# 64-token attention: shifting each lane behind its own norm, and clearing the pad behind the last lane

**Trace summary.** How to read it: one execution, slowest core, us unless ns; L and a number is a source line. 1 busy time by engine, 2 the same in 40 slices (tenths; PEclk the granted TensorE clock), 3 DMA queues, 4 the chain that set the end, 5 groups by cost and what they waited for, 6 DMA issues and landing times.

```text
span 2821.2 us, 62773 instructions
## 1 busy us (share of the span) xinstructions
PE 2640.0 (94%) x23748; PEld 1795.2 (64%) x23748; DVE 1943.3 (69%) x5617; ACT 1858.7 (66%) x4392; POOL 1051.2 (37%) x876
## 2 busy tenths in 40 slices
PE   7999999899999998999999997999898997989998
PEld 5665657458888884688888884554455563553554
DVE  5564747488878777789898986774774326765774
ACT  5676767427676671678777875885776416866874
POOL 2322324113333320555555552552453014542551
PEclk9999999999999999999999999999999999999999
DMA  1010000000000001000000003210210002201210
GB/s 56 1 43 1 13 9 1 4 10 2 2 2 2 2 2 56 24 2 2 2 2 2 2 2 114 50 42 8 65 46 12 24 1 72 50 24 34 50 39 16
DMA packets 35278, 63.09 MB, mean 22 GB/s; under 512 B 11526, under 2 KB 15654, under 8 KB 33830
## 3 DMA queue, kind: packets, MB, share of 16 engines
q1 hardware_dynamic: 34982, 59.07, 7.6%
HBM read 23.48 MB, written 1.15 MB: 9 GB/s over the span
## 4 chain that ended last, share of the span: by engine, by line
PE 73%; DVE 12%; ACT 7%; issue 3%; SPq 2%; POOL 1%; DMA 1%; DVEq 0%; ACTq 0%; POOLq 0%
PE bank L804 63%; PE bank L1033 5%; PE bank L1153 3%; SPq L770 2%; PE bank L880 1%; ACT low L1364 1%; DVE low L1709 1%; DVE low L1687 1%; ACT work L1400 1%; ACT work L1303 1%; DVE halves L1702 1%; DMA work<-work 1%; DVE work L1589 1%; ACT bank L1279 1%; ACT squared L1281 1%
## 5 line engine op out<-in xcount | busy, mean ns | idle before, releaser
L1271 ACT ACTIVATE low<-bank 128x512 f32<-128x512 f32 (+3 forms) x512 | 427.7, 945 | 0.0
L804 PE MATMUL bank<-table_keys,halves 128*128 128x512 f32 (+3 forms) x1536 | 417.9, 380 | 1.2 <-ACT low L1364 1.0
L1364 ACT ACTIVATE low<-bank,low 128x512 f32<-128x512 f32 (+23 forms) x384 | 227.2, 592 | 248.9 <-DVE low L1709 244.9
L804 PE MATMUL bank<-work 128*64 128x128 f32 (+6 forms) x4192 | 344.9, 296 | 41.4 <-DVE work L1796 20.4
L804 PEld LDWEIGHTS bank<-work 128*64 128x64 f32 (+4 forms) x4192 | 249.7, 145 | 205.3 <-issue 151.7
L1709 DVE TENSOR_REDUCE low<-bank 128x1 f32<-128x512 f32 (+22 forms) x512 | 286.3, 569 | 94.5 <-PE bank L804 89.9
L1899 POOL TENSOR_TENSOR halves<-squared,const 128x512 fp32r<-128x512 f32 x128 | 136.9, 1070 | 510.9 <-PE bank L804 510.9
L1271 ACT ACTIVATE work<-bank 128x512 f32<-128x512 f32 (+4 forms) x389 | 199.8, 539 | 136.0 <-PE bank L804 70.2
L804 PEld LDWEIGHTS bank<-table_keys,halves 128*128 128x128 f32 x1536 | 243.6, 190 | 47.8 <-issue 13.3
L1400 ACT ACTIVATE work<-work 128x192 f32<-128x192 f32 (+1 forms) x512 | 218.8, 431 | 37.7 <-DVE work L1789 37.7
L1948 POOL TENSOR_TENSOR work<-work 128x768 f32<-128x768 f32 x128 | 187.7, 1466 | 136.0 <-DVE work L1800 136.0
(11 more groups left out here) (202 smaller groups left out, 5701.5 us busy)
## 6 DMA issues: line engine op xcount, KB each, us to landing
work<-work SPq DMA_DIRECT2D x512, 64.0 KB, 2.0
slot<-in_wW SPq DMA_DIRECT2D x4, 1605.5 KB, 7.0
slot<-in_wA SPq DMA_DIRECT2D x4, 837.0 KB, 6.2
table_low<-embv_padded SPq DMA_DIRECT2D x2, 1536.0 KB, 6.3
table<-in_dft SPq DMA_DIRECT2D x1, 3072.0 KB, 11.9
slot<-in_wE SPq DMA_DIRECT2D x2, 584.0 KB, 4.3
const<-in_const SPq DMA_DIRECT2D x1, 1094.5 KB, 5.3
squared<-in_x SPq DMA_DIRECT2D x4, 256.0 KB, 6.3
```

Of the source, the lines that this page charges most:

```text
L804: return pe.matmul(o, l, r, start=start, stop=stop)
L1271: return act.activation(dst, src, ACT.Identity)
L1364: act.activation(PR[t.G % 4][:, 0:n], bank[t.G % 2][:, 0:n], ACT.Exp, bias=NBR[:, t.G % 4:t.G % 4 + 1], accum_out=RSR[:, t.G % 8:t.G % 8 + ...
```

**Starting point.**

| | us |
|---|---|
| median of 3 runs | 2825.42 |
| lowest, highest | 2820.93, 2825.87 |
| profiled execution, own time | 2822.93 |
| span of the profile | 2821.2 |

**Task.**

```python
def shift_token(t):                      # half of the features come from the token before
    t1, t2 = jnp.split(t, 2, axis=-1)
    t2 = jnp.pad(t2, ((0, 0), (1, 0), (0, 0)))[:, :-1]
    return jnp.concatenate([t1, t2], axis=-1)

def _layer(x, wqkv, qs, ksc, wo, lg, lb, w1, b1, w2, b2):
    h = shift_token(x)
    q, k, v = heads(jnp.split(h @ wqkv, 3, axis=-1))      # 8 heads of 64
    q, k = rotary_xpos(l2norm(q) * qs, l2norm(k) * ksc)
    o = local_attention(q, k, v)         # blocks of 64 tokens look at themselves and the block before
    x = x + o @ wo
    h = layernorm(shift_token(x)) * lg + lb
    ...                                  # gated MLP
    return x

x = x + _L1_ffn_ref(_layernorm(x), ...)  # the two layers; twice in the network
```

**Change tried.** The pad is cleared when GpSimd has shifted the last of the four lanes, not before the first; the waits for the norms of all lanes ahead of the first shift are gone, so that each lane's shift waits for its own norm. VectorE waits for the clearing ahead of the first scores of each stage.

```diff
             def w_scores(s):
                 small = small_w[:, s.n % 4]
+                if s.c == 0 and s.hp == 0 and s.i == 0:
+                    dve.wait_ge(sem("pad_cleared"), s.n // (DEPTH_W * C * PAIRS * NT // 2) + 1)
                 banks = [full(s.k + a) for a in range(2)]
...
                 if s.n == 0:
                     pool.memset(shifted[half:P, :, 0:1], 0.0).then_inc(sem("first_cleared"), 1)
                     pool.wait_ge(sem("first_cleared"), 1)
-                if s.c == 0 and s.via == "norm":
-                    for lane in range(C):
-                        source_ready(pool, s, lane)
-                    stage = s.n // (2 * DEPTH_W * C)
-
-                    pool.memset(PW.rearrange("p a b t -> p (a b) t")[:, :, 0:P], 0.0).then_inc(sem("pad_cleared"), 1)
-                    pool.wait_ge(sem("pad_cleared"), stage + 1)
                 pool.tensor_copy(shifted[0:half, s.c, :], inner[0:half, s.c, :])
                 pool.tensor_copy(shifted[half:P, s.c, 1:T], inner[half:P, s.c, 0:T - 1]).then_inc(sem("shift_done"), 1)
                 pool.wait_ge(sem("shift_done"), s.n + 1)
+                if s.c == C - 1 and s.via == "norm":
+                    stage = s.n // (2 * DEPTH_W * C)
+
+                    pool.memset(PW.rearrange("p a b t -> p (a b) t")[:, :, 0:P], 0.0).then_inc(sem("pad_cleared"), 1)
+                    pool.wait_ge(sem("pad_cleared"), stage + 1)
```

More of the change, by code:

```diff
@@ L1866, in shift @@
                     pool.wait_ge(sem("first_cleared"), 1)
-                if s.c == 0 and s.via == "norm":
-                    for lane in range(C):
-                        source_ready(pool, s, lane)
+                pool.tensor_copy(shifted[0:half, s.c, :], inner[0:half, s.c, :])
+                pool.tensor_copy(shifted[half:P, s.c, 1:T], inner[half:P, s.c, 0:T - 1]).then_inc(sem("shift_done"), 1)
+                pool.wait_ge(sem("shift_done"), s.n + 1)
+                if s.c == C - 1 and s.via == "norm":
                     stage = s.n // (2 * DEPTH_W * C)
@@ L1873, in shift @@
                     pool.wait_ge(sem("pad_cleared"), stage + 1)
-                pool.tensor_copy(shifted[0:half, s.c, :], inner[0:half, s.c, :])
-                pool.tensor_copy(shifted[half:P, s.c, 1:T], inner[half:P, s.c, 0:T - 1]).then_inc(sem("shift_done"), 1)
-                pool.wait_ge(sem("shift_done"), s.n + 1)
             def gate(s):
```

**Outcome.** New time over old: 0.9955, so close to no change.

| | before | after |
|---|---|---|
| median | 2821.05 us (7 runs) | 2806.45 us (7 runs) |
| lowest, highest | 2812.70, 2825.87 | 2802.60, 2812.51 |
| span of the profile | 2821.2 | 2802.7 |
| its granted clock, mean | 0.977 | 0.985 |

The ratio is 0.9955, with a 95% interval of 0.9937 to 0.9974. Of 2821.05 us that is 12.7 us less, between 7.3 and 17.8; the two medians themselves lie 14.6 us apart. The four further runs of the kernel before that made seven have a median of 2817.2, lower than that of the three of the start, 2825.42; 34 more runs, taken with the experiments, have a median of 2819.33. Single executions of one and the same kernel are up to 25 us apart (2810.82 to 2835.99 in those 34), so a few microseconds are told apart by the traces, not by the times.

A forecast was written before the change was run, and what follows sets the result against it. The prediction took the critical path to be held at each stage's start by one hand-over, GpSimd's shift of lane 0. Hand-over 10 plus clock 1 made about 11 us, 2825.4 to 2814.4, range 2808.5 to 2820.0.

The forecast's parts named there:

- the main mechanism: At each 64-token stage's start, waits for three further lanes and the clearing leave TensorE's chain: 5.0 us, twice, so 10.
- The sum: Over both attention stage entries, 10 us from the hand-over plus 1 from the clock: 2825.4 to 2814.4 us.
- the forecast gain: About 11 us over the two stage entries: 10 from the earlier start of TensorE, 1 from the clock.
- The first projection: TensorE's first projection of each stage, needing only lane 0, was to start near 1730.9 instead of 1735.91: 5.0 us earlier.
- The clock: First projections of each stage at full clock instead of 0.50 after shorter idle: 1.0 us less per stage, half counted.
- the full effect: Full clock halves the 2.10 us stretch of first projections: 1.0 us less per stage.
- The way to a slower kernel: Thinner projection start leaves TensorE at half clock over 30 us more: 15 or 16 us lost, 2831 us; slower: chance 0.03.

**Why the gain was forecast about right and the time was not.**

**The main cause.** The kernel became faster by 12.7 us (7.3 to 17.8), mainly because the chain into each of the two 64-token stages became 5.02 us shorter: from the end of lane 0's norm to VectorE's first rotary product it is 9.46 us before and 4.44 after, in both entries, 10.0 us in all. That such microseconds reach the end about one for one was shown in the other direction: with the pad cleared five times over ahead of the first shift the entries became 11.5 us longer together, and the kernel took 11.6 us more (7.3 to 16.1). In the traces the changed kernel's lead of 5.02 us in each stage is still 4.30 and 5.14 us some 187 us behind the entries. With the waits for the further lanes alone taken away the entries gave 5.6 us and the time 8.2 (5.1 to 11.3); with the clearing alone moved behind the last lane the entries gave 2.9 us, and the time, 1.1 less, does not tell that from nothing.

**The direction and the main mechanism were right.** The prediction said that TensorE stands idle for 6.4 us for a shift of lane 0 that is held back by norms and a clearing it does not need, that both leave the chain, and that the clearing and the new wait behind it cost nothing. The clearing now ends at 1734.33, 8.1 us behind lane 0's norm, where 6.7 had been forecast; but GpSimd's next work begins only at 1736.13, held by a transfer, and VectorE's first scores, which wait for the clearing, only at 1756.05.

**The step that failed is the level that the gain was taken from.** The sum went from 2825.42, the median of three runs, to 2814.4, with 2808.5 as the low end; the measured 2806.45 lies 2 us under that and 8 us under the sum. More runs of the kernel before showed a median of 2821.05 in seven and 2819.33 in 34 others, so the start was 4.4 to 6.1 us high, about half of the effect. Taken from 2821.05, the forecast gain would have given 2810. The 3.6 us that remain are not explained by the entries, which gave 10.0 us and not more than the 11 forecast; seven runs of the changed kernel spread over 9.9 us, and a kernel whose entries are shorter still by 0.8 us had a median of 2810.36 in twelve others. The forecast gain of 11 us lies inside the measured interval; the range should have been laid around a start that was itself uncertain by several microseconds, and reached lower.

**The first projection was to start 5.0 us earlier; it started 4.49 and 4.61 earlier.** The two copies were taken at 0.60 and 0.61 us. The second of them now began beside VectorE's norm of lane 1 and took 0.98, and that norm, which had begun beside the first copy, took 0.94 instead of 0.69 (0.82 in the second entry). The rows before could not show it, as there the copies began only when the norms were done. The 0.12 us between the two entries is a small clearing of one column of `shifted` (0.10 us, from 1726.35) that GpSimd does once, in the first stage: before, it was over while GpSimd waited for the other lanes.

**The clock was to give about half a microsecond per entry; it gave about 0.95.** Before, ScalarE's square came 2.17 us behind the start of a projection at half clock; with the clock at full speed and no other wait it comes 1.21 behind, as the second entry of a kernel shows whose first square waits for lane 0 alone. In the changed kernel's trace the clock was 1.00 over the first projection in both entries. Half of the full effect had been counted.

**A wait was left out: ScalarE's first square waits for the norms of all four lanes.** The prediction let the chain behind the first projection move forward as a whole. Before, that wait was long over when the projection ended: lane 3's norm ended at 1732.96, and the square began at 1738.08. After the change it is the last to be met: the norm ends at 1729.78, the square begins at 1729.86. The square writes where that norm reads. With the first square put in the slot of lane 0 and waiting for lane 0 alone, it started 0.54 us earlier behind the projection in the second entry and 0.21 in the first, where the clock fell early in that execution. So the second entry adds up as 4.61 for the start, 0.95 for the clock, less 0.54 for the wait: 5.02; the first as 4.49 + 0.95 less 0.42 for the wait (1.63 less the 1.21 of a projection at full clock): 5.02. Per entry 5.5 had been forecast; that it came so near is in part luck, as the clock's larger gain made up for the longer copies and the wait.

**The way to a slower kernel did not come.** It needed over 30 us more at half clock. Over the 20 us behind lane 0's norm the clock is 0.91 and 1.00 instead of 0.83 in both entries. In the first entry it falls 1.2 us behind the start of the first projection, but the lead of 5.02 us at the first rotary product is still 5.02 at GpSimd's first addition (9.91 us behind lane 0's norm instead of 14.93).

**Why the two profiled spans differ by 18.5 us and not by 10.** 3.2 of the 8.5 us lie ahead of the first entry, where the end of lane 0's first norm lies anywhere from 1721.4 to 1729.4 us in the six traces of kernels that do the same up to it. Most of the others come from the clock away from the entries. About 430 us behind the first entry the kernel before ran at the lower clock for a while and the changed kernel did not (0.90 and 1.00 over 2150 to 2200 us), and there, within 50 of VectorE's instructions, the lead grew from 4.78 to 8.83 us. It does not follow the length of the entries: the clock is 0.90 over the same stretch in the kernel whose first square waits for lane 0 alone, with entries shorter still, and 1.00 in the one with only the waits for the further lanes taken away, with longer entries. Behind the second entry the lead fell from 5.14 to 2.10 us in one such place and rose from 2.10 to 6.13 in another. So single traces differ by about 4 us for one such stretch, and this is taken as variation between executions.

**What stays open.** Whether the change has also a small lasting effect on the clock cannot be told at this spread. There is no sign of one: the mean granted clock is 0.979 over the 34 runs of the kernel before and 0.981 over the seven after, about 0.002 more, and the entries alone make 0.002 by the two traces (0.08 and 0.17 more over 20 us each, of 2821 us).

**What to carry to other kernels.**

Where the first consumer of a stage needs one part and its producer waits for all, count what the trace shows between the two: the kernel gains it in full only if nothing else waits for all the parts; so list every engine's wait at the entry, also those that are met long before they matter, since one of them is the next bound. Work moved forward beside another engine's work is not priced by its duration when it ran alone. And where single runs are 25 us apart and the effect is 10, the start of the sum needs a range of its own.

**What the runs showed of the hardware.**

GpSimd's copies of half a lane, 0.60 and 0.61 us alone, took 0.95 to 1.15 us where they began while VectorE multiplied two tiles in SBUF (its norm), and that product took up to 0.94 instead of 0.69 where it began while a copy ran. The one that began first kept its time: a copy from 1726.51 on took its 0.60 us though a norm began at 1726.72. The later one was longer by the overlap less about 0.14 us: the norm from 1726.72 met 0.39 us of that copy and took 0.25 more, the copy from 1727.15 met 0.51 us of that norm and took 0.37 more, and with only the waits for the further lanes taken away a copy met 0.64 us of a norm and took 0.51 more. So the later one finished about as if it had stood still until the first was done, save for its first 0.14 us. GpSimd's clearing beside the same products took its usual 1.38 us, and they their 0.69 (the kernel with the waits alone taken away). The Trainium skill, "SBUF — State Buffer", in its section "Who interferes with whom", says that a VectorE instruction with two SBUF inputs contends with a GpSimd instruction that reads SBUF and not with one that only writes it; the traces agree on both halves.

TensorE's granted clock fell to its lower level, 1.2 GHz, ahead of or at the first projections where it had stood idle for 3.24, 4.06 and 6.4 us, and stayed at 2.4 GHz through them behind 1.81 us, in the second entry; behind 1.94 us, in the first, it fell within them, 1.2 us behind their start in the changed kernel and 0.8 in the kernel whose first square waits for lane 0 alone.
